# A transformer block on one core: other buffers and engines for the first batch's q and k, and a new instruction order

## What was changed

The first batch's q and k no longer share all their buffers: the raw q lies in `attn`, the rotated k in `hid` and k's split parts in `h_hi`, all of which are free at that time. VectorE does RP0 to RP2 and RP6 to RP11 of that batch and GpSimd RP3 to RP5 (before: VectorE RP0 to RP5, GpSimd RP6 to RP11). The selectors pass through `hid` and `h_hi` instead of `qk_raw` and `high_low`. The identity comes by a DMA of its own ahead of x, and the FFN weights are loaded behind the second batch's x (XL0.1), which waits for the first batch's transposes. The residual's first load waits for the rotation. The test on the weights takes sums of squares on ScalarE and one transpose on TensorE (MX) in place of maxima on VectorE and a reduction over partitions on GpSimd. A step WU for transposes of the identity exists with counts of zero. All the lists have a new order.

```diff
-TILE_IN = 16
+WARM_UPS = (0, 0)
 ORDER = {
     "sp": """
-        XL0.0 CL0.0 FL0.0 SL0.0 XL0.1 RL0.0 WS0.0 WS1.0 WS2.0 WS3.0 RD0.0 RD1.0 RD2.0 RD3.0 WS0.1 MD0.0 XL0.2 ...
+        ID0.0 XL0.0 CL0.0 XL0.1 FL0.0 SL0.0 WS0.0 WS1.0 WS2.0 WS3.0 RL0.0 RD0.0 RD1.0 RD2.0 RD3.0 XL0.2 MD0.0 ...
...
     "pe": """
-        XT0.0@0 XT1.0@1 QK0.0@2 QK1.0@3 QK2.0@4 QK3.0@5 V0.0@6 V1.0@0 WT0.0@1 ... WT10.0@4 FLAG0.0 G0.0@5 U0.0@6 G1.0@0 U1.0@1
-        ... G5.0@0 U4.0@1 U5.0@2 XT0.1@3 XT1.1@4 QK0.1@6 A0.0@51 A1.0@03 A2.0@24 ...
+        WU0.0 XT0.0@0 XT1.0@1 WU1.0 V0.0@2 QK0.0@3 QK1.0@4 QK2.0@5 QK3.0@6 V1.0@0 WT0.0@1 ... MX0.0@0 WT6.0@1 FLAG0.0 ... WT10.0@4
+        A0.0@56 G0.0@1 A1.0@02 G1.0@5 G2.0@6 U0.0@0 A2.0@21 G3.0@3 G4.0@4 A3.0@02 U1.0@1 G5.0@5 U2.0@0 A4.0@12 U3.0@6 U4.0@0 ...
...     (last batch)
-        ... ON2.6@3 DN0.7@2 A5.7@61 B21.6@54 A6.7@03 DN1.7@6 MT0.7@1 ...
+        ... B16.7@01 DN0.7@5 B17.7@24 ON1.7@6 PV8.7 ... B22.7@12 DN1.7@4 B23.7@56 ON2.7@0 PV12.7 ...
...
     "act": """
-        WL0.0 WQ0.0 SL0.0 XT0.0 XT1.0 QK0.0 QK1.0 HI0.0 WC0.0 QK2.0 QK3.0 HI1.0 WC1.0 WC2.0 WT0.0 ... WT6.0 HI2.0 WT7.0 ...
+        WL0.0 WO0.0 WQ0.0 XT0.0 XT1.0 SL0.0 QK0.0 QK1.0 QK2.0 QK3.0 HI0.0 HI1.0 HI2.0 HI3.0 WC0.0 WC1.0 SQ0.0 SQ1.0 WC2.0 SQ2.0 WT0.0 ...
...
     "dve": """
-        ST0.0 NM0.0 NM1.0 NM2.0 NM3.0 WQ0.0 WC0.0 XT0.0 XT1.0 RP0.0 ... RP5.0 LO0.0 V0.0 ST0.1 V1.0 LO1.0 SQ0.0 WT0.0 ...
+        WQ0.0 ST0.0 WC0.0 NM0.0 NM1.0 NM2.0 NM3.0 XT0.0 XT1.0 V0.0 RP0.0 ST0.1 RP1.0 RP2.0 RP6.0 RP7.0 LO0.0 RP8.0 RP9.0 RP10.0 RP11.0
+        LO1.0 LO2.0 LO3.0 V1.0 SQ0.0 WT0.0 MX0.0 WT1.0 ... WT8.0 A0.0 A1.0 A2.0 A3.0 G0.0 ...
...
     "pool": """
-        WQ0.0 RS0.0 WC0.0 RP6.0 RP7.0 RP8.0 SQ0.0 RP9.0 RP10.0 RP11.0 RS0.1 NM0.1 ...
+        WQ0.0 WC0.0 RS0.0 RS0.1 RP3.0 RP4.0 RP5.0 NM0.1 ...
...
-        start_t = attn[:, 0:2, :].rearrange("p t d -> p (t d)")
+        squares = h_lo[:, 0:3, :].rearrange("p j c -> p (j c)")
+        spread = o_t[:, 0:P]
+        start_raw = attn[:].rearrange("p (e t) d -> p e (t d)", e=2)
+        start_t = res[:, 0:2, :].rearrange("p t d -> p (t d)")
...
+        def raw_at(n):
+            return start_raw if n == 0 else qk_raw
+        def rot_at(n):
+            return hid if n == 1 else rot
+        def parts_at(n):
+            return h_hi[:, 2:6, :].rearrange("p (e s) c -> p e s c", e=2) if n == 1 else high_low
...
-                    sp.dma_start(cst[:], consts).then_inc(const_in, 16)
+                    sp.dma_start(cst[:, C_MASK:], consts[:, C_MASK:]).then_inc(const_in, 16)
...
                 elif kind == "RL":
                     need(sp, out_stored, 16 * b)
+                    if b == 0:
+                        sp.wait_ge(start_rope_done, 9)
                     sp.dma_start(res[:], by_tile(x[b])).then_inc(res_in, 16)
...
+                elif kind == "WO":
                     act.wait_ge(wo_in, 16)
-                    nc.scalar.copy(wo_hi[:], wo_raw).then_inc(w3_hi_ready, 1)
+                    nc.scalar.copy(wo_hi[:], wo_raw).then_inc(wo_hi_ready, 1)
...
+                elif kind == "SQ":
+                    act.wait_ge(ffn_w_float, i + 1)
...
+                    nc.scalar.activation(squares, w_nat[:, i, :], ACT.Square, accum_out=spread[:, 1 + i:2 + i]).then_inc(squares_summed, 1)
...
                 elif kind == "SQ":
-                    dve.wait_ge(ffn_w_float, 3)
-                    for w in range(3):
...
-                        nc.vector.tensor_tensor_reduce(out=h_lo[:, 0:3, :].rearrange("p j c -> p (j c)"),
-                                                       in0=w_nat[:, w, :], in1=w_nat[:, w, :], scale=1.0, scalar=0.0,
-                                                       op0=ALU.mult, op1=ALU.max, accum_out=square[:, w:w + 1])\
-                            .then_inc(squares_max, 1)
...
+                    dve.wait_ge(squares_summed, 3)
+                    nc.vector.tensor_reduce(spread[:, 0:1], spread[:, 1:4], AX.X, ALU.max).then_inc(row_sums_max, 1)
...
-                elif kind == "SQ":
-                    pool.wait_ge(squares_max, 4)
-                    nc.gpsimd.partition_all_reduce(square[:, 0:1], square[:, 3:4], P, bass.bass_isa.ReduceOp.max).then_inc(all_max, 1)
```

More of the change, by code:

```diff
@@ new lines @@
+        ID0.0 XL0.0 CL0.0 XL0.1 FL0.0 SL0.0 WS0.0 WS1.0 WS2.0 WS3.0 RL0.0 RD0.0 RD1.0 RD2.0 RD3.0 XL0.2 MD0.0 WS0.1 WS1.1 WS2.1 MD1.0
+        WS3.1 RD0.1 MD2.0 XL0.3 RD1.1 MD3.0 WS0.2 RD2.1 WS1.2 MD0.1 RD3.1 MD1.1 MD2.1 WS2.2 WS3.2 RD0.2 RD1.2 MD3.1 RD2.2 ST0.0 XL0.4
+        RL0.1 MD0.2 RD3.2 MD1.2 WS0.3 WS1.3 WS2.3 MD2.2 WS3.3 RD0.3 RD1.3 MD3.2 RD2.3 ST0.1 XL0.5 RL0.2 MD0.3 RD3.3 MD1.3 WS0.4 WS1.4
+        WS2.4 MD2.3 WS3.4 RD0.4 RD1.4 MD3.3 RD2.4 ST0.2 XL0.6 RL0.3 MD0.4 RD3.4 MD1.4 WS0.5 WS1.5 WS2.5 MD2.4 WS3.5 RD0.5 RD1.5 MD3.4
@@ L97 @@
[L97 to L108, removed]
@@ new lines @@
+        MX0.0@0 WT6.0@1 FLAG0.0 WT7.0@0 WT8.0@2 WT9.0@3 WT10.0@4 A0.0@56 G0.0@1 A1.0@02 G1.0@5 G2.0@6 U0.0@0 A2.0@21 G3.0@3 G4.0@4
+        A3.0@02 U1.0@1 G5.0@5 U2.0@0 A4.0@12 U3.0@6 U4.0@0 U5.0@1 XT0.1@2 XT1.1@3 A5.0@62 QK0.1@3 MT0.0@6 A6.0@24 QK1.1@3 A7.0@60
+        A8.0@24 QK2.1@5 A9.0@36 G0.1@0 V0.1@2 V1.1@4 B0.0@36 QK3.1@1 A10.0@32 G1.1@6 DN0.0@3 DN1.0@2 U0.1@5 B1.0@41 A11.0@30 U1.1@2
+        MT1.0@4 A12.0@30 B2.0@15 G2.1@4 A13.0@61 B3.0@35 U2.1@0 A14.0@23 G3.1@6 B4.0@51 A15.0@23 PV0.0 U3.1@5 B5.0@12 PV1.0 PV2.0
@@ new lines @@
+        B23.0@45 PV12.0 A10.1@36 A11.1@24 A12.1@15 PV13.0 PV14.0 PV15.0 B0.1@03 V0.2@6 ON3.0@2 MT1.1@4 B1.1@03 B2.1@15 V1.2@4 AT1.0@6
+        QK3.2@2 B3.1@03 A13.1@15 A14.1@46 G1.2@2 U1.2@0 B4.1@13 A15.1@54 PV0.1 B5.1@62 A16.1@15 B6.1@34 G2.2@6 A17.1@02 A18.1@31 PV1.1
+        PV2.1 MT2.1@5 U2.2@4 B7.1@02 A19.1@35 PV3.1 G3.2@1 B8.1@60 ON0.1@2 B9.1@35 A20.1@60 U3.2@4 B10.1@32 A21.1@60 G4.2@5 B11.1@36
+        PV4.1 PV5.1 PV6.1 A22.1@20 B12.1@36 A23.1@14 PV7.1 U4.2@5 G5.2@3 ON1.1@2 MT3.1@6 B13.1@01 B14.1@45 OP0.0@6 OP1.0@2 AT0.1@0
@@ new lines @@
+        B15.1@13 B16.1@45 U5.2@6 XT0.3@2 XT1.3@1 A0.2@30 B17.1@46 PV8.1 PV9.1 PV10.1 A1.2@53 A2.2@04 B18.1@62 PV11.1 QK0.3@1 ON2.1@5
+        A3.2@62 B19.1@30 A4.2@41 DN0.2@5 B20.1@36 A5.2@02 B21.1@41 QK1.3@3 MT0.2@0 A6.2@65 B22.1@42 PV12.1 A7.2@13 B23.1@04 A8.2@62
+        QK2.3@5 A9.2@01 A10.2@43 A11.2@62 PV13.1 PV14.1 PV15.1 A12.2@01 G0.3@4 ON3.1@3 MT1.2@6 DN1.2@2 AT1.1@0 B0.2@61 B1.2@35 U0.3@4
+        V0.3@2 V1.3@6 B2.2@10 B3.2@34 A13.2@52 QK3.3@1 G1.3@6 U1.3@0 A14.2@35 B4.2@42 PV0.2 A15.2@16 B5.2@35 A16.2@42 G2.3@0 B6.2@13
@@ new lines @@
+        A17.2@65 PV1.2 PV2.2 PV3.2 B7.2@41 MT2.2@2 U2.3@3 ON0.2@6 A18.2@54 B8.2@20 G3.3@1 A19.2@32 B9.2@50 U3.3@4 A20.2@65 B10.2@30
+        G4.3@2 A21.2@65 B11.2@30 PV4.2 PV5.2 PV6.2 A22.2@13 A23.2@06 B12.2@54 PV7.2 U4.3@5 G5.3@1 ON1.2@4 MT3.2@3 OP0.1@0 B13.2@62
+        B14.2@34 OP1.1@5 AT0.2@6 B15.2@02 B16.2@13 U5.3@4 XT0.4@0 XT1.4@5 A0.3@21 B17.2@63 PV8.2 PV9.2 PV10.2 A1.3@42 A2.3@16 B18.2@30
+        PV11.2 QK0.4@5 ON2.2@4 A3.3@30 B19.2@21 A4.3@65 DN0.3@4 B20.2@23 A5.3@10 B21.2@65 QK1.4@2 MT0.3@1 A6.3@34 B22.2@60 PV12.2
@@ new lines @@
+        A7.3@52 B23.2@16 A8.3@30 QK2.4@4 A9.3@15 A10.3@62 A11.3@30 PV13.2 PV14.2 PV15.2 A12.3@15 G0.4@6 ON3.2@2 MT1.3@3 DN1.3@0 AT1.2@1
+        B0.3@35 B1.3@24 U0.4@6 V0.4@0 V1.4@3 B2.3@51 B3.3@26 A13.3@40 QK3.4@5 G1.4@3 U1.4@1 A14.3@24 B4.3@60 PV0.3 A15.3@53 B5.3@24
+        A16.3@60 G2.4@1 B6.3@52 A17.3@34 PV1.3 PV2.3 PV3.3 B7.3@65 MT2.3@0 U2.4@2 ON0.3@3 A18.3@46 B8.3@01 G3.4@5 A19.3@20 B9.3@41
+        U3.4@6 A20.3@34 B10.3@21 G4.4@0 A21.3@34 B11.3@21 PV4.3 PV5.3 PV6.3 A22.3@52 A23.3@13 B12.3@46 PV7.3 U4.4@4 G5.4@5 ON1.3@6
@@ new lines @@
+        MT3.3@2 OP0.2@1 B13.3@30 B14.3@26 OP1.2@4 AT0.3@3 B15.3@10 B16.3@52 U5.4@6 XT0.5@1 XT1.5@4 A0.4@05 B17.3@32 PV8.3 PV9.3 PV10.3
+        A1.4@60 A2.4@53 B18.3@21 PV11.3 QK0.5@4 ON2.3@6 A3.4@21 B19.3@05 A4.4@34 DN0.4@6 B20.3@02 A5.4@51 B21.3@34 QK1.5@0 MT0.4@5
+        A6.4@26 B22.3@31 PV12.3 A7.4@40 B23.3@53 A8.4@21 QK2.5@6 A9.4@54 A10.4@30 A11.4@21 PV13.3 PV14.3 PV15.3 A12.4@54 G0.5@3 ON3.3@0
+        MT1.4@2 DN1.4@1 AT1.3@5 B0.4@24 B1.4@06 U0.5@3 V0.5@1 V1.5@2 B2.4@45 B3.4@03 A13.4@61 QK3.5@4 G1.5@2 U1.5@5 A14.4@06 B4.4@31
@@ new lines @@
+        MT0.5@4 A6.5@03 B22.4@25 PV12.4 A7.5@61 B23.4@42 A8.5@05 QK2.6@3 A9.5@46 A10.5@21 A11.5@05 PV13.4 PV14.4 PV15.4 A12.5@46 G0.6@2
+        ON3.4@1 MT1.5@0 DN1.5@5 AT1.4@4 B0.5@06 B1.5@13 U0.6@2 V0.6@5 V1.6@0 B2.5@64 B3.5@12 A13.5@35 QK3.6@6 G1.6@0 U1.6@4 A14.5@13
+        B4.5@25 PV0.5 A15.5@60 B5.5@13 A16.5@25 G2.6@4 B6.5@61 A17.5@03 PV1.5 PV2.5 PV3.5 B7.5@26 MT2.5@5 U2.6@1 ON0.5@0 A18.5@32
+        B8.5@54 G3.6@6 A19.5@15 B9.5@34 U3.6@2 A20.5@03 B10.5@14 G4.6@5 A21.5@03 B11.5@14 PV4.5 PV5.5 PV6.5 A22.5@61 A23.5@40 B12.5@32
@@ new lines @@
+        A7.7@13 B22.6@40 A8.7@65 PV12.6 B23.6@14 A9.7@03 A10.7@65 PV13.6 PV14.6 A11.7@12 A12.7@40 PV15.6 A13.7@36 ON3.6@5 MT1.7@1
+        B0.7@24 B1.7@10 A14.7@23 B2.7@46 A15.7@12 B3.7@03 A16.7@46 AT1.6@5 B4.7@01 A17.7@32 PV0.7 B5.7@40 A18.7@16 MT2.7@3 A19.7@24
```

(93 more changed lines are left out.)

260 lines of the change are left out of this document (111 added, 149 removed).

## The computation

```python
# x: 8 x 512 x 256, 16 heads of 16; FFN hidden 768, integer weights scaled by 1/127
xn = layernorm(x)
q, k, v = (xn @ wq + bq), (xn @ wk + bk), (xn @ wv + bv)       # by head
q, k = rope(q), rope(k)                                        # even/odd rotation
scores = q @ k.T / 4 + causal
s = softmax(scores) @ v @ wo + bo
h = silu(xn @ wg.T) * (xn @ wu.T)
g = silu(h @ wd.T)
out = x + s * g
```

## Where the time went without the edit

| | before |
|---|---|
| time, median of 3 runs | 586.78 us (582.73 to 592.04) |
| the profiled execution | 582.29 us, span 580.6 us |
| busy: PE, DVE, ACT, POOL | 514.7, 467.3, 328.4, 293.6 us |
| granted TensorE clock, mean | 0.952 |
| chain that ended last | PE 54%, DVE 16%, POOL 8%, issue 7%, ACT 5%, DMA 4%, SP queue 4% |
| largest groups | maxima on DVE 235.1 us, exponentials on ACT 180.2 us, masks on POOL 109.1 us |

### Profiler output for the unedited kernel

The page is one execution under the profiler, slowest core; times in us unless marked ns, Lnnn a source line. Parts: engine busy times, 40 slices in busy tenths (PEclk is TensorE's granted clock), DMA queues, the critical chain, the costliest instruction groups (busy, mean ns, idle before and its releaser), DMA issues.

```text
span 580.6 us, 11710 instructions
## 1 busy us (share of the span) xinstructions
PE 514.7 (89%) x3716; PEld 353.9 (61%) x3716; DVE 467.3 (80%) x1461; ACT 328.4 (57%) x676; POOL 293.6 (51%) x411
## 2 busy tenths in 40 slices
PE   1667889999899989998999989998999989998963
PEld 1555666576567666675667666675667666664632
DVE  3586889996999879987998969987898879977713
ACT  2554246766566646666466645666566645745560
POOL 1217467359624955378625954478525931412430
PEclk9979799999999989999899989999899989995888
DMA  8525851735534454445535453446625443422021
GB/s 268 190 84 154 173 161 47 165 94 167 149 74 127 121 154 102 89 135 167 148 76 148 113 168 75 96 126 166 165 58 129 116 163 71 98 76 58 3 76 36
DMA packets 47694, 69.46 MB, mean 120 GB/s; under 512 B 5480, under 2 KB 22632, under 8 KB 47632
## 3 DMA queue, kind: packets, MB, share of 16 engines
q1 hardware_dynamic: 46544, 67.62, 42.9%
q10 hardware_dynamic: 1088, 1.05, 0.6%
HBM read 38.11 MB, written 29.36 MB: 116 GB/s over the span
## 4 chain that ended last, share of the span: by engine, by line
PE 54%; DVE 16%; POOL 8%; issue 7%; ACT 5%; DMA 4%; SPq 4%; ACTq 0%; DVEq 0%; POOLq 0%
PE ps_w L514 29%; PE ps_w L526 12%; PE ps_o L612 8%; DVE ps_w L828 8%; POOL rope_t L424 4%; POOL rot L427 3%; SPq L487 3%; PE ps_w L621 2%; DVE high_low L816 2%; DMA gate<-L_attn_wo 2%; DVE row_max L828 2%; DVE hid L861 1%; DVE h_lo L393 1%; DMA q_st<-minus_max 1%; ACT qk_raw L704 1%
## 5 line engine op out<-in xcount | busy, mean ns | idle before, releaser
L828 DVE CUSTOM_DVE_ANT_0 ps_w<-ps_w,cst 128x512 f32<-128x512 f32 (+3 forms) x512 | 235.1, 522 | 18.1 <-PE ps_w L526 16.6
L723 ACT ACTIVATE probs<-ps_w 128x512 f32<-128x512 f32 (+1 forms) x384 | 180.2, 531 | 93.5 <-PE ps_w L526 91.5
L910 POOL TENSOR_SCALAR_AFFINE_SELECT probs<-probs 128x256 f32<-128x256 f32 x256 | 109.1, 441 | 208.5 <-ACT probs L723 207.6
L526 PE MATMUL ps_w<-q_st,k_st 52*128 52x512 f32 (+3 forms) x512 | 83.5, 373 | 11.0 <-DMA q_st<-minus_max 7.5
L526 PE MATMUL ps_w<-k_st,q_st 48*128 48x512 f32 (+3 forms) x512 | 79.6, 361 | 10.9 <-DVE row_max L828 10.4
L612 PE MATMUL ps_o<-probs,vals 128*32 128x512 f32 (+3 forms) x1024 | 88.1, 452 | 0.5 <-POOL probs L910 0.5
L514 PE MATMUL ps_w<-xt_hi,wgu_hi 128*128 128x512 f32 x192 | 82.2, 428 | 3.2 <-DVE row_max L828 1.6
L514 PE MATMUL ps_w<-xt_lo,wgu_hi 128*128 128x512 f32 x192 | 77.7, 405 | 0.0
L526 PEld LDWEIGHTS ps_w<-q_st,k_st 52*128 52x128 f32 x512 | 44.6, 190 | 54.2 <-issue 26.0
L828 DVE DVE_READ_ACCUMULATOR2_ANT row_max<- 128x1 f32 x512 | 72.2, 141 | 0.0
L526 PEld LDWEIGHTS ps_w<-k_st,q_st 48*128 48x128 f32 x512 | 45.4, 192 | 41.7 <-issue 18.7
(11 more groups left out here) (87 smaller groups left out, 887.8 us busy)
## 6 DMA issues: line engine op xcount, KB each, us to landing
parts_q<-high_low SPq DMA_DIRECT2D x48, 256.0 KB, 3.7
parts_k<-high_low SPq DMA_DIRECT2D x48, 256.0 KB, 3.0
q_st<-parts_q SPq DMA_DIRECT2D x64, 192.0 KB, 3.7
k_st<-parts_k SPq DMA_DIRECT2D x64, 192.0 KB, 4.4
...
q_st<-minus_max SPq DMA_DIRECT2D x256, 4.0 KB
...
```

Of the source, the lines that this page charges most:

```text
L526: last = pe.matmul(dst[j][:, col:col + w], lhs, rhs, start=True, stop=True)
L723: nc.scalar.activation(probs[:, (pair % 2) * SLOTS + slot, col:col + WIDTH[c]], w_of(kind, b, 3 * pair + c // 2, c % 2)[:, 0:WIDTH[c]], AC ...
L828: last = nc.vector.tensor_tensor_reduce(out=ps[:, col:col + w], in0=ps[:, col:col + w], in1=cst[:, C_MASK + SEQ - w:C_MASK + SEQ], scale=1 ...
L910: nc.gpsimd.affine_select(out=v, in_=v, compare_op=ALU.is_ge, fill=0.0, base=0, pattern=[[0, 2], [1, P]], channel_multiplier=-1).then_inc( ...
```

## Timing with the edit

Faster: a run takes 4.3% less time than it did.

The changed kernel takes 560.1 us (median of 4 runs, 558.96 to 564.23) where the kernel before takes 587.45 us: a ratio of 0.957, 95% interval 0.950 to 0.964. Beside later experiments both were timed again on one chip: 561.33 us against 583.88 us, 22.6 us less, ratio 0.961 (0.957 to 0.964).

The account below looks back on a forecast made before the run. TensorE was taken to bound the kernel, busy 514.7 of 580.6 us, so only its idle time could be won: 586.8 - 4 (start) - 5 (end), with 0 for the middle, gives 578 us, range 566 to 590.

Parts of the forecast that it names:

- the middle is 95% TensorE, the same work in another order: 0 us, give or take 5: Middle of the kernel: TensorE is already 95% busy there, so reordering the same work wins 0 us, give or take 5.
- 4 us won: Start, 20 to 60 us: of TensorE's 12.3 us idle, 4 us won by earlier k, stacks and scores.
- k was expected ready near 31 us: Start: own buffers and VectorE make the first batch's k ready near 31 us; before, GpSimd held it until 44.3 us.
- stacks near 41 us: Start: stacks read by the first scores issued near 41 us, before from 54.0; scores start about 13 us earlier.
- The late FFN weights: Start: weights expected near 28 us; holding TensorE while scores wait for stacks, with small middle losses, could give 592 us.
- 5 of 6.6 us won: End: the last batch's down products, 6.6 us, move from before its softmax into idle gaps; perhaps 5 us won.

## Review

### Why the prediction was wrong

The forecast was 578 us, 9 us faster; 27 us were measured, and 22.6 us when both kernels were timed again on one chip. The direction came out right by a cause that was not in the sum at all.

**The main cause.** The kernel before counted the tanh of gate and of down products on one semaphore, and ScalarE ran them in another order than the counts assumed. In six batches of the middle VectorE waited 3.8 us at the first gate step for the tanh of an unrelated down product, TensorE then waited 1.4 us for a bank, and in five of the six a spell of 3.4 us at half clock followed. Giving the down tanh a semaphore of its own, and nothing else, took the kernel from 582.45 to 562.67 us; putting the shared count back into a mix of the changed start and the old order took it from 574.08 to 593.78 us. That is some 20 us, most of what the whole change wins (the period of a batch: 64.8 us to 61.2). Whether the new order would have shortened that wait with the shared count left in place was not tried.

**The step that failed: "the middle is 95% TensorE, the same work in another order: 0 us, give or take 5".** It failed in two ways. First, the diff was read as a new order, and the split of a semaphore in it was passed over. Second, 95% busy was taken for full. Of 64.8 us a batch 2.9 were idle, and part of the 61.9 busy was matmuls at a lower clock: with the split alone the batch has 1.1 us idle and 60.1 busy, so 1.8 us of each go. The waits of VectorE in the middle would have shown it: one line, 22.9 us in 6 waits, a gate step held by the tanh of a down product. The profile counts time at half clock as busy.

**The start, "4 us won".** Wrong in sign: the changed start costs 11.3 and 11.4 us when the rest is the old order, with one counter and with two. The forecast of its parts had the right direction and was too favourable in size. k was expected ready near 31 us and its last rotation ended at 37.1; stacks near 41 us, and they were issued at 47.6. The late FFN weights were named as a cost, but what held their casts was ScalarE's list, where they stand behind the split of k: with the load put first again TensorE's wait for the casts was still 14.6 us. Moving the casts up as well, and x's normalisation ahead of the weights' low parts, took that wait to 4.0 us and gained nothing, since waits for the stacks (5.4 us) and for the squares (5.1 us) appeared. Own buffers and VectorE, with nearly the old order around them, gained some 4 us by ratio or nothing (intervals 0.956 to 0.965 and 0.962 to 0.972). So the loss lies in the new order of the start, and which of its parts makes the 11 us stays open.

**The end, "5 of 6.6 us won".** Right, in size and in kind: the old end in the changed kernel costs 7.2 us (568.49 against 561.33), and the new end in the kernel with split counters gained some 6 us by ratio, with TensorE's idle time behind the seventh batch's last maxima down from 17.0 to 11.1 us. The down products fill gaps of the last softmax.

**How it adds up.** Each trace can be cut at two marks, the last transposed maxima of the second and of the seventh batch (us):

| profiled execution | up to the second batch's mark | the next five periods | from there to the end |
|---|---|---|---|
| before | 172.6 | 323.9 | 84.1 |
| before, with the counter split | 169.7 | 305.8 | 84.0 |
| after | 178.0 | 307.0 | 77.5 |
| after, another execution | 178.9 | 302.9 | 80.4 |

The counter gives 2.9 and 18.1 us and nothing at the end. The rest of the change then costs 8.3 to 9.2 us up to the second mark, less than the 11 us that the changed start cost with the old order behind it. It takes between 1.2 us more and 2.9 us less in the next five periods (the upper value holds a period of 66.0 us with a spell at half clock, where 60.4 is usual), and wins 3.6 to 6.5 us at the end. These executions are one of the fastest of the kernels without the new order and the slowest of the changed one, so the medians are kinder to it: by ratio to the kernel before, 0.957 and 0.961 for the whole change against 0.967 for the split alone. That the new order of the middle has a hand in it (periods of 60.4 us against 61.2) is argued from these periods, not shown by an edit. The new lists also hang on the second counter: the first gate step of the third batch would wait on VectorE for the count that the tanh of a down product completes, and ahead of that product TensorE's list has a score product that needs the bank which the gate step holds. This was read from the lists, not tried.

**The clock.** The kernel before shows 0.952 and the changed one 0.965 in the mean. The spell in five of the middle's batches, which followed a stretch with TensorE busy for 1.34 of 3 us, goes with the wait. The earliest of the six batches with this wait had TensorE busy for 1.54 of 3 us there and no spell. In the kernel in which only the gate step was moved, TensorE still waits up to 1.1 us in each batch, and no spell follows between 100 and 500 us.

**A version that beats both.** The old start with the split counter, and the changed lists from the middle on, took 554.53 us (552.54 to 560.00), against 561.33 for the changed kernel and 583.88 for the one before on the same chip.
